# Starting a loop over head pairs before the last input chunk is normalised

## What was changed

The loop begins when three chunks are through. On TensorE the third product of the last chunk stands ahead of step 2 and the transposes of its `z` ahead of steps 6 and 7; on VectorE the residual sum and centring stand ahead of step 2, the variance ahead of step 4, the scaling ahead of step 5; on GpSimd the squares stand ahead of step 2, the reciprocal root ahead of step 4; on ScalarE the copies to `zt` ahead of steps 6 and 7. SyncE's queue loads the first four graphs after the first chunk's `z` and `zt`. The weight products move to the start, between the first and the second product of the first chunk. The input chunks 2 and 3 are loaded only when chunks 0 and 1 have landed. The PSUM banks of the loop are numbered anew.

```diff
--- before.py
+++ after.py
@@ -95,7 +95,7 @@
         m_o = sb("m_o", [P, T, K])
         m_l = sb("m_l", [P, T, K])
 
-        SC, PT, AY, CT, WO = 0, 2, 4, 5, 7
+        SC, CT, PT, AY, WO = 0, 2, 4, 6, 7
 
         s_ld_x = [sem(f"x_loaded{c}") for c in range(CHUNKS)]
         s_ld_adj = sem("adj_loaded")
@@ -240,6 +240,9 @@
 
         LAST = CHUNKS - 1
 
+        def ahead_of(i, par, p, step):
+            return type(i) is int and (i * 2 + par) * NS + p == step
+
         def apart(eng):
             eng.sem_inc(s_apart, 1)
 
@@ -258,12 +261,14 @@
             xv = x.rearrange("b (p t) k -> p b (t k)", t=T)
             xd = xs[:, :, :, :].rearrange("p b t k -> p b (t k)")
             for c in range(CHUNKS):
+                if c >= 2:
+                    sp.wait_ge(s_ld_x[c - 2], 16)
                 sp.dma_start(xd[:, c * CB:(c + 1) * CB, :], xv[:, c * CB:(c + 1) * CB, :]).then_inc(s_ld_x[c], 16)
                 if c == 0:
                     sp.dma_start(adj_raw[:, :, :], adj.rearrange("(p t) m -> p t m", t=T)).then_inc(s_ld_adj, 16)
             ov = out.rearrange("b (p t) k -> p b (t k)", t=T)
-            sp.wait_ge(s_zt, 2 * CHUNKS)
-            sp.wait_ge(s_z, T * CHUNKS)
+            sp.wait_ge(s_zt, 2)
+            sp.wait_ge(s_z, T)
 
             def last_of(g):
                 return (g + 1) * HP if type(g) is int and g < MIX_BEHIND else g * NS + NS - MIX_BEHIND
@@ -294,6 +299,8 @@
             for par in range(2):
                 load_t(1, par, False)
                 load(1, par, False)
+            sp.wait_ge(s_zt, 2 * CHUNKS)
+            sp.wait_ge(s_z, T * CHUNKS)
             with nc.Fori(2, B // 2, engines=[mybir.EngineType.SP]) as i:
                 for par in range(2):
                     load_t(i, par, False)
@@ -340,7 +347,7 @@
                 power(1, c)
                 residual_bias(c)
             squares(1, 2)
-            for c in range(CHUNKS):
+            for c in range(LAST):
                 if c + 2 < CHUNKS:
                     power(1, c + 2)
                     residual_bias(c + 2)
@@ -385,6 +392,10 @@
 
             def attend(i, par):
                 for p in range(NS):
+                    if ahead_of(i, par, p, 2):
+                        squares(2, LAST)
+                    if ahead_of(i, par, p, 4):
+                        power(2, LAST)
                     residual(i, par, p)
                     bias(i, par, p)
                     normalise(i, par, p)
@@ -434,26 +445,31 @@
             act.wait_ge(s_adj_tp, 1)
             act.activation(adj_t[:, :, :].rearrange("p t n -> p (t n)"), bank[0], ACT.Copy).then_inc(s_adj_t, 1)
             pairs_to_sbuf(0)
+            act.wait_ge(s_wt, 1)
+            act.activation(head_wt[:, :, :], bank[4].rearrange("d (h k) -> d h k", h=HEADS), ACT.Copy)
+            act.activation(head_b[:, :], bank[5][:, 0:HEADS], ACT.Copy).then_inc(s_wt_sb, 1)
             first_to_sbuf(0)
-            for c in range(CHUNKS):
+            act.wait_ge(s_gram, 1)
+            act.activation(gram[:, :, :].rearrange("p h k -> p (h k)"), bank[6], ACT.Copy).then_inc(s_gram_sb, 1)
+            act.wait_ge(s_slope, 1)
+            act.activation(slope_w[:, :, :].rearrange("p h k -> p (h k)"), bank[7][:, 0:HP * K], ACT.Copy, scale=SLOPE)
+            act.activation(slope_b[:, :], bank[5][:, 0:1], ACT.Copy, scale=SLOPE).then_inc(s_slope_sb, 1)
+            act.wait_ge(s_ld_w, 5 * 16)
+            act.activation(out_ws[:, :, :], out_w[:, :, :], ACT.Copy, scale=1.0 - SLOPE).then_inc(s_ws, 1)
+            for c in range(LAST):
                 second_to_sbuf(c)
-                if c == LAST:
-                    act.wait_ge(s_ld_w, 5 * 16)
-                    act.wait_ge(s_wt, 1)
-                    act.activation(head_wt[:, :, :], bank[2].rearrange("d (h k) -> d h k", h=HEADS), ACT.Copy)
-                    act.activation(head_b[:, :], bank[3][:, 0:HEADS], ACT.Copy).then_inc(s_wt_sb, 1)
-                    act.activation(out_ws[:, :, :], out_w[:, :, :], ACT.Copy, scale=1.0 - SLOPE).then_inc(s_ws, 1)
-                if c + 1 < CHUNKS:
-                    pairs_to_sbuf(c + 1)
-                    first_to_sbuf(c + 1)
+                pairs_to_sbuf(c + 1)
+                first_to_sbuf(c + 1)
                 if c >= 1:
                     graphs_to_sbuf(c - 1)
-            act.wait_ge(s_gram, 1)
-            act.activation(gram[:, :, :].rearrange("p h k -> p (h k)"), bank[3], ACT.Copy).then_inc(s_gram_sb, 1)
-            act.wait_ge(s_slope, 1)
-            act.activation(slope_w[:, :, :].rearrange("p h k -> p (h k)"), bank[2][:, 0:HP * K], ACT.Copy, scale=SLOPE)
-            act.activation(slope_b[:, :], bank[4][:, 0:1], ACT.Copy, scale=SLOPE).then_inc(s_slope_sb, 1)
-            graphs_to_sbuf(LAST)
+            second_to_sbuf(LAST)
+            graphs_to_sbuf(LAST - 1)
+
+            def last_graphs_to_sbuf(j):
+                i = 2 * LAST + j
+                act.wait_ge(s_xt, i + 1)
+                act.activation(zt[:, 2 * i:2 * i + 2, :].rearrange("k b n -> k (b n)"), bank[WO], ACT.Copy)\
+                    .then_inc(s_zt, 1)
 
             def y_to_sbuf(i, par, p):
                 s = pair_at(i, par, p, "y_sb")
@@ -520,6 +536,9 @@
 
             def attend(i, par):
                 for p in range(NS):
+                    for j in range(2):
+                        if ahead_of(i, par, p, 6 + j):
+                            last_graphs_to_sbuf(j)
                     y_to_sbuf(i, par, p)
                     back(i, par, p)
                     values(i, par, p)
@@ -693,6 +712,14 @@
 
             def attend(i, par):
                 for p in range(NS):
+                    if ahead_of(i, par, p, 2):
+                        residual_sum(LAST)
+                        dve.wait_ge(s_x1, T * CHUNKS)
+                        centre(2, LAST)
+                    if ahead_of(i, par, p, 4):
+                        variance(2, LAST)
+                    if ahead_of(i, par, p, 5):
+                        second_norm(LAST)
                     reciprocal(i, par, p)
                     weigh(i, par, p)
                     whole(i, par, p)
@@ -779,46 +806,52 @@
                                                 z[:, t, g:g + 2, :].rearrange("p b k -> p (b k)"), ident[:, :])
                     last.then_inc(s_xt, 1)
 
+            def last_graphs_transposed(j):
+                pe.wait_ge(s_z, T * CHUNKS)
+                if j == 0:
+                    pe.wait_ge(s_x1, T * CHUNKS)
+                else:
+                    pe.wait_ge(s_zt, 2 * LAST + 1)
+                for a in range(2):
+                    for t in range(T):
+                        g = LAST * CB + 2 * (2 * j + a)
+                        last = pe.transpose(bank[WO][:, a * N + t * P:a * N + (t + 1) * P],
+                                            z[:, t, g:g + 2, :].rearrange("p b k -> p (b k)"), ident[:, :])
+                last.then_inc(s_xt, 1)
+
             transpose_pairs(0)
+            pe.wait_ge(s_ld_w, 5 * 16)
+            for h in range(HEADS):
+                pe.transpose(bank[4][:, h * K:(h + 1) * K], head_w[0:K, h, :], ident[0:K, 0:K])
+            pe.transpose(bank[5][:, 0:HEADS], head_b_rows[:, :], ident[0:HEADS, 0:HEADS]).then_inc(s_wt, 1)
             first_product(0)
-            for c in range(CHUNKS):
+            pe.wait_ge(s_wt_sb, 1)
+            for h in range(HEADS):
+                for r in range(2):
+                    last = pe.matmul(bank[6][r * K:(r + 1) * K, h * K:(h + 1) * K], head_wt[:, h, :],
+                                     head_wt[:, h, :], start=True, stop=True)
+            last.then_inc(s_gram, 1)
+            for h in range(HEADS):
+                rows = slice((h % 2) * K, (h % 2 + 1) * K)
+                q = h // 2
+                pe.matmul(bank[7][rows, q * K:(q + 1) * K], head_wt[:, h, :], out_w[:, h, :], start=True, stop=True)
+            for h in range(HEADS):
+                for r in range(2):
+                    last = pe.matmul(bank[5][r * K:(r + 1) * K, 0:1], out_w[:, h, :], head_b[:, h:h + 1],
+                                     start=(h == 0), stop=(h == HEADS - 1))
+            last.then_inc(s_slope, 1)
+            pe.wait_ge(s_gram_sb, 1)
+            pe.wait_ge(s_slope_sb, 1)
+            for c in range(LAST):
                 second_product(c)
-                if c == LAST:
-                    pe.wait_ge(s_cc, T * CHUNKS)
-                    pe.wait_ge(s_ld_w, 5 * 16)
-                    for h in range(HEADS):
-                        pe.transpose(bank[2][:, h * K:(h + 1) * K], head_w[0:K, h, :], ident[0:K, 0:K])
-                    pe.transpose(bank[3][:, 0:HEADS], head_b_rows[:, :], ident[0:HEADS, 0:HEADS]).then_inc(s_wt, 1)
-                if c + 1 < CHUNKS:
-                    transpose_pairs(c + 1)
-                    first_product(c + 1)
+                transpose_pairs(c + 1)
+                first_product(c + 1)
                 third_product(c)
-                if c == LAST:
```

(37 more changed lines are left out.)

## What the kernel has to compute

```python
h = jnp.maximum(_layernorm(x, axis=-1), 0.0)
x = x + _L0_gnn_ref(h, adj, adj, L0_gnn_weight, L0_gnn_bias)      # diffusion conv
h = jnp.maximum(_layernorm(x, axis=-1), 0.0)
x = x + _L1_gnn_ref(h, adj, ...)                                  # graph attention

# _L0: x_stack = [x0, A x0, 2 A(A x0) - x0, A x0, 2 A(A x0) - x0]; concat @ weight + bias
# _L1: 8 heads, and then one output layer over their concatenation, each:
def gat_layer(x, graph, W, b):
    h = x @ W
    s = jnp.einsum('bnd,bmd->bnm', h, h) * graph
    s = jnp.where(s == 0.0, NEG_INF, s)
    a = jax.nn.softmax(s, axis=2)
    return jnp.einsum('bnm,bmd->bnd', a, h) + b
```

## Baseline

| | before |
|---|---|
| median of 3 runs | 795.28 us (791.9 to 795.68) |
| the profiled execution's own time | 795.17 us |
| its span in the trace | 793.4 us |
| PE (TensorE matmul) busy | 727.8 us, 92% |
| DVE (VectorE) busy | 660.7 us, 83% |
| ACT (ScalarE) busy | 612.2 us, 77% |
| POOL (GpSimd) busy | 438.1 us, 55% |
| chain that ended last | PE 64%, ACT 20%, DVE 6%, issue 6% |

### Its profile

The page is one execution under the profiler, slowest core; times in us unless marked ns, Lnnn a source line. Parts: engine busy times, 40 slices in busy tenths (PEclk is TensorE's granted clock), DMA queues, the critical chain, the costliest instruction groups (busy, mean ns, idle before and its releaser), DMA issues.

```text
span 793.4 us, 19878 instructions
## 1 busy us (share of the span) xinstructions
PE 727.8 (92%) x6365; PEld 511.0 (64%) x6365; DVE 660.7 (83%) x933; ACT 612.2 (77%) x1800; POOL 438.1 (55%) x796
## 2 busy tenths in 40 slices
PE   1898568999999999999999999999999999999994
PEld 1665445666666667666676666666666666666663
DVE  5475457989999999999999999898999999999972
ACT  1222237888889988898888888988888888889882
POOL 5655315565656555555565656565555655565641
PEclk9999759999999999999999999999999999999997
DMA  7000000000000000000000000000000000000000
GB/s 170 1 0 1 1 20 8 12 11 15 15 13 13 13 13 13 13 13 13 13 13 13 13 13 13 13 13 10 10 13 7 13 13 13 13 13 13 7 8 7
DMA packets 25829, 12.05 MB, mean 15 GB/s; under 512 B 12360, under 2 KB 25680, under 8 KB 25808
## 3 DMA queue, kind: packets, MB, share of 16 engines
q1 hardware_dynamic: 22736, 10.76, 5.5%
q10 hardware_dynamic: 3072, 1.02, 0.6%
HBM read 3.38 MB, written 2.10 MB: 7 GB/s over the span
## 4 chain that ended last, share of the span: by engine, by line
PE 64%; ACT 20%; DVE 6%; issue 6%; POOL 2%; DMA 1%; ACTq 0%; POOLq 0%; SPq 0%; DVEq 0%
PE psum L930 15%; PE psum L905 15%; PE psum L890 11%; ACT pt L505 8%; ACT u L492 7%; PE psum L945 5%; PE psum L852 5%; PE psum L961 4%; PE psum L956 3%; ACT cat L517 2%; PE psum L741 2%; PE psum L734 2%; ACT y L466 2%; POOL sq L321 1%; DVE hn L564 1%
## 5 line engine op out<-in xcount | busy, mean ns | idle before, releaser
L374 POOL TENSOR_SCALAR u<-u,rs 128x256 f32<-128x256 f32 x576 | 344.3, 617 | 8.6 <-DVE rs L667 7.8
L492 ACT ACTIVATE u<-u,shift 128x256 f32<-128x256 f32 x576 | 285.0, 500 | 9.6 <-POOL shift L362 9.6
L633 DVE TENSOR_TENSOR u<-psum,neg_adj 128x1024 f32<-128x1024 f32 (+1 forms) x160 | 175.9, 1099 | 55.1 <-PE psum L890 54.0
L362 POOL TENSOR_SCALAR shift<-least_u 128x4 f32<-128x4 f32 (+1 forms) x160 | 31.7, 198 | 298.6 <-DVE rs L667 191.0
L643 DVE SCALAR_TENSOR_TENSOR u<-u 128x1024 f32<-128x1024 f32 (+1 forms) x160 | 187.0, 1169 | 3.4
L654 DVE TENSOR_REDUCE least_u<-u 128x4 f32<-128x1024 f32 (+1 forms) x160 | 175.8, 1099 | 0.2
L905 PE MATMUL psum<-ident,u 128*128 128x128 f32 x1152 | 162.8, 283 | 5.2 <-POOL u L374 5.2
L905 PEld LDWEIGHTS psum<-ident,u 128*128 128x128 f32 x1152 | 124.6, 142 | 57.1 <-issue 55.1
L505 ACT ACTIVATE pt<-psum 128x1024 f32<-128x1024 f32 (+1 forms) x160 | 148.9, 931 | 5.7 <-PE psum L905 5.7
L930 PE MATMUL psum<-pt,z_now 128*64 128x256 f32 x1024 | 135.6, 385 | 15.9 <-ACT pt L505 12.9
L890 PE MATMUL psum<-zt_now,y 64*128 64x256 f32 x1024 | 139.2, 391 | 1.0 <-DVE u L633 0.5
(11 more groups left out here) (74 smaller groups left out, 573.3 us busy)
## 6 DMA issues: line engine op xcount, KB each, us to landing
zt_now<-zt SPq DMA_DIRECT2D x64, 64.0 KB, 2.0
xs<-in_x_dram SPq DMA_DIRECT2D x4, 512.0 KB, 11.2
z_now<-z SPq DMA_DIRECT2D x32, 64.0 KB, 2.0
out_dram<-xs SPq DMA_DIRECT2D x32, 64.0 KB, 1.6
head_w<-in_L_gnn_Wh_dram ACTq DMA_DIRECT2D x2, 256.0 KB
adj_raw<-in_adj_dram SPq DMA_DIRECT2D x1, 256.0 KB, 4.7
out_w<-in_L_gnn_W_out_dram ACTq DMA_DIRECT2D x1, 256.0 KB
l_raw<-in_L_gnn_weight_dram ACTq DMA_DIRECT2D x2, 80.0 KB, 4.7
```

The costliest lines, as they stand in the source:

```text
L374: last = pool.tensor_scalar(here, here, rs[:, s.buf, h * T + t:h * T + t + 1], 1.0, ALU.mult, ALU.mult)
L492: last = act.activation(here, here, ACT.Exp, bias=shift[:, s.buf, row], scale=-MASKED, accum_out=total[:, s.buf, row])
L633: dve.tensor_tensor(u[:, s.buf, 0:m, :, :].rearrange("p h t n -> p h (t n)"), psum[:, SC:SC + m, :], adj2, ALU.mult).then_inc(a_u, 1)
```

## On the chip

About level: a run takes 0.46% less time than it did.

| | before | after |
|---|---|---|
| median of 10 runs each | 795.25 us (791.82 to 797.97) | 790.47 us (790.0 to 791.53) |
| ratio | 1 | 0.9954, 95% interval 0.9936 to 0.9973 |
| the profiled execution's own time | 795.17 us | 790.62 us |
| its span in the trace | 793.4 us | 788.8 us |
| PE, DVE, ACT, POOL busy | 727.8, 660.7, 612.2, 438.1 us | 728.0, 661.0, 612.0, 437.8 us |

The kernel became 4.8 us faster, 0.46%. The busy times are the same, so all of the gain is idle time that went away. The chain that ended last has nearly the same shares too: PE 64%, ACT 20%, DVE 7% (6% before), issue 6%.

A forecast was written before the change was run, and what follows sets the result against it. TensorE (97.99 of 100 us busy) and VectorE (91.09) fill the steady loop, left alone; the gain lies before it. 16 less 4, less 5.5, less 1 leaves about 6 us: 789 us, range 782 to 796 us.

The forecast's parts named there:

- the loop can start some 16 us earlier: Loop start: step 0 needs only the third chunk's z, so it could start about 86 instead of 101.99 us.
- the weight products moved to the start: First chunk's chain: gram products 1.15 us, all weight products with copies 4 us, shifting every later chunk.
- the last chunk's third product and norm work between the first steps: Pipeline fill: about 5.5 us of TensorE ahead of step 2, 6.8 us of VectorE; 5 to 6 us given back.
- the transposes of that chunk's z: Loop, ahead of steps 6 and 7: they cost TensorE about 1 us net.
- The likeliest outcome: Whole kernel: faster by over 0.5%, chance 0.66.
- the class that had 0.26: Whole kernel: time within 0.5% of before, chance 0.26.
- the way to be slower: Before the loop: TensorE idles 5 us, third product takes 11 us at half clock; weights 6 us; kernel 800 us.
- VectorE's idle gap of 2.56 us: Filling of the pipeline: VectorE's idle gap holds only 2.56 us of its about 6.8 us of norm work.

## Review

### Why the prediction was right, and where its terms were off

The forecast was 789 us, a sum of four terms: the loop can start some 16 us earlier, less 4 us for the weight products moved to the start, less 5 to 6 us for the last chunk's third product and norm work between the first steps, less 1 us for the transposes of that chunk's z. These terms leave 5.5 us, which the prediction rounded to 6. Measured were 790.47 us against 795.25 us, 4.8 us less, and the range of 782 to 796 us holds it. The likeliest outcome, faster by over 0.5% with a chance of 0.66, is not what the median shows: 0.46% lies in the class that had 0.26, though the interval of 0.27 to 0.64% has the bound within it.

Where the gain went is read below by the lead. It is how much earlier VectorE's n-th product of the scores with the mask, one for each pair of heads and called a weighting here, starts in one trace than in the trace of before.

**The main cause of the gain.** The loop over pairs no longer waits for the last chunk's norm and the load behind it, for which TensorE stood idle for 7.79 and 3.40 us before 102 us. Its first product starts at 89.47 instead of 101.99 us. The lead is 12.44 us at the first weighting, 5.90 at the fourth, 4.70 at the sixth and 4.6 us at the end, so the last chunk's work, now in the pipeline's fill, gives most of the start back. An earlier start does reach the end: with the weight products put back to the end of the prologue, the first weighting came 4.85 us earlier still, 2.84 of them by an earlier z and 2.01 by TensorE's full clock behind it, and the kernel took 785.78 us. In that run the first product started at 85.75 us, which is the forecast's 16 us without its term for the weight products. The change's other parts, the later input loads, the earlier loads of `z` and `zt` and the new bank numbers, were not tried alone; in that run, which has them, the third chunk's z was 0.40 us later than before.

**The weight products at the start: the size was right, the way was not.** The third chunk's z was 3.24 us later, where 4 us were forecast for the products and their copies at the start. But only 1.62 us were there at the first chunk's residual sum (41.61 to 43.23 us); the forecast had put all of it on the products and copies themselves. At the start TensorE was at half clock either way, and the second product that followed took 1.96 us for its first four matmuls instead of 3.78, so part of the products' time came back. The other 1.62 us came in the last chunk's first product, between 67 and 71 us: its 16 matmuls took 3.68 us instead of 2.05, and the mean granted clock from 65 to 70 us was 0.75. In the traces of before and of the kernel with the weight products back the 16 matmuls took 2.05 us at a clock of 1.00. Why the clock fell is open, so half of this term came out by luck.

**The clock behind the idle stretch: named as the way to be slower, and it came, but smaller.** The prediction's way to 800 us was that TensorE idles some 5 us ahead of the third chunk's transposes, falls to half clock, and needs 11 us for the last chunk's third product. TensorE idled 5.15 us ahead of the third chunk's transposes, and these took 1.97 us, the scores 2.08 us, against 1.09 and 1.13 us where the weight products filled that stretch. The third product took 6.4 us (92.85 to 99.28 us): its first four matmuls took 2.94 us, and the next eight 1.05 us, which is their time at full clock.

**Third product and norm between the steps: 6.5 us given back where 5 to 6 were forecast.** The lead fell from 12.44 to 5.90 us over the first four weightings. The first step is 3.41 us. With the third product moved ahead of the loop 2.14 us of it went away, and the kernel took 786.5 us. That is 4.0 us less than the kernel after took, but 1.6 us of it came later, at the sixth weighting, by the clock alone. The forecast saw VectorE's wait for it; it did not see that ScalarE waits too, for the copy of the second pair's y, with the first pair's exponentials in line behind. The next two steps, 1.93 and 1.20 us, are VectorE's variance, z and a masking operation slowed beside GpSimd: with the last chunk's norm left out they were 0.01 and 0.00 us, and the kernel took 786.71 us, again with 1.6 us of the gain by the clock at the sixth weighting. VectorE's idle gap of 2.56 us, which was to hold part of the work, did hold part of it, but it lay ahead of the second weighting alone.

The masking operation between the second and third weighting has both its inputs in SBUF; it began at 103.97 us while GpSimd's squares ran to 104.71, and ended 1.1 us after them. The Trainium skill (SBUF — State Buffer, section "SBUF: two separate sides") says that a VectorE operation with two SBUF inputs and a GpSimd operation that reads SBUF exclude each other for a whole instruction. The trace agrees: 1.82 us there against 1.23 us with the squares left out.

**The transposes ahead of steps 6 and 7: 1 us forecast, 1.2 us measured, for another reason.** The term was put down to TensorE's work. What the trace shows is a wait: ScalarE's second copy to zt stands behind the exponentials of its step, and TensorE waits 1.95 us for it ahead of its next step. Without transposes and copies the lead stays at 5.78 us and the kernel took 788.89 us.

**A price in the fill that no term had.** Ahead of the sixth weighting 16 matmuls (eight products of the transposed weights `pt` with `z`, eight transposes of the next weights `u`) took 1.98 and 1.82 us in after, and before has part of that stretch at half clock too. They took 1.08 and 1.09 us both with the third product early and with the norm left out. That is 1.63 us that neither the forecast nor the change touched, and it makes those two edits look better than their own steps. Why the clock stayed up there is open.

### What to carry to other kernels

When a prologue is overlapped with a pipeline's fill, look for the engine that paces the fill (here VectorE) and for the queues that run in order: a late piece of work on one engine holds whatever stands behind its reader on the next one. Work that only has to be done sometime belongs into a stretch in which an engine waits anyway; here 5.15 us of TensorE's waiting took the weight products or the third product, and by the medians that was 4.7 or 4.0 us less than the kernel after took, in both with a part by TensorE's clock. And to see where an expected gain went, subtract the n-th start of one repeated operation in two traces: the steps in that difference say where to look. At each step look at the durations of the same matmuls as well: a step can be the clock and not the edit.

### What the runs showed of the hardware

The same idle times before the same work ended in different clocks. Ahead of the last chunk's first product TensorE idled 2.15 us and 0.74 us in every trace; the 16 matmuls took 2.05 us at full clock in before and with the weight products late, and 3.78 us at half clock with the third product early. All four traces with the weight products at the start show the fall (3.66 to 3.78 us) and the two others don't, but why it falls in one and not in the other was not tried.

One kernel can also differ between executions by its clock alone: with the weight products late, two executions with a mean granted clock of 0.988 took 784.32 and 784.67 us, and two with 0.980 and 0.981 took 788.22 and 786.9 us. The Trainium skill (TensorE: Matmul & The Clock Gate, "Part 1: The HAM clock gate (the "warmup" mystery)") says that the number of matmuls that run slowly at the start differs between runs of the same kernel. These runs show a spread of 3.9 us that goes with the mean clock; where in the kernel the slow matmuls of the two longer executions lie, no trace here shows. So a change of under 4 us in the prologue of this kernel is better read step by step from leads in the traces, with the clock of each stretch beside them, than from a few times; a trace is one execution, and its end is no better than one time.
